# Cross attention as one straight list of jobs over eight units, batch 0 first, with unit 0's context scaled during the tree attention

## The diff under test

The cross attention's jobs become one straight list without a loop, in which the units run 0 to 7, batch 0's four chunks first, and buffers alternate by the unit's parity. The order within a unit is another: `phase(u)` starts unit u's softmax while the last tiles of unit u-1 are finished and unit u+1 is begun, and `close(u)` interleaves the softmax of the last two units. The banks of `out`, `out2`, `turn` and `query` go round three in the order of the list. Unit 0's numerators and inverses are loaded during the tree attention (after item 4's inversion) and multiplied there at the end of the last item. The inversion of the last item's denominators moves into the cross attention (`unpack`), behind unit 0's first norm.

```diff
         core.bo_all = sb("bo_all", [P, D])
         core.tree_cT = sb("tree_ctxT", [P, ND, CH])
+        core.tree_inv = sb("tree_inverse", [P, ND, CH])
+        core.packed = sb("packed", [P, 4 * S // P])
+        core.den_d = scratch("den_d", [B * H, S])
         core.tree_cT_loaded = stack.enter_context(nc.semaphore("tree_ctxT_loaded"))
...
-                invert(j)
-            load_tree_context(core, sp, 0, 0)
+                invert_denominators(core, sp, j)
+                if j == QUADS:
+                    load_tree_context(core, sp, 0, 0)
             for c in range(QC):
                 store(ITEMS - 1, c)
-            invert(ITEMS - 1)
-            sp.wait_ge(inverse_stored.sem, inverse_stored.done(ITEMS - 1))
 
         @block.tensor
         def _(pe):
@@ -925,6 +924,8 @@
                 nc.vector.reciprocal(packed[:], packed[:]).then_inc(inverted.sem, 1)
 
             def at(j, n, more):
+                if not more and n == len(STEPS) + DEN_LAG:
+                    scale_tree_context(nc, core, dve, 0)
                 if n < len(STEPS) and span_of(n)[1]:
...
+                if more and n == len(STEPS) + AHEAD - 1:
                     invert(j)
 
             run(dve, at)
...
 
+def invert_denominators(core, sp, j):
+
+    rows = core.den_d.rearrange("(j h) (e t) -> j (h e) t", h=4, t=4 * core.S // P)
+    sp.wait_ge(core.inverse_stored.sem, core.inverse_stored.part(j, 0))
+    sp.dma_start(core.packed[:], rows[j]).then_inc(core.packed_loaded, 16)
+    sp.wait_ge(core.inverted.sem, core.inverted.done(j))
+    sp.dma_start(core.inverse_d.rearrange("(j h) (e t) -> j (h e) t", h=4, t=4 * core.S // P)[j], core.packed[:])\
+      .then_inc(core.inverse_stored.sem, 16)
+
+
+INVERSE_LOADS = 4
+
+
 def load_tree_context(core, sp, b, c):
 
+    sp.wait_ge(core.inverse_stored.sem, core.inverse_stored.done(b * QUADS + QUADS - 1))
     sp.dma_start(core.tree_cT[:], core.ctxT_d[b * QUADS:(b + 1) * QUADS].rearrange(
         "m p (i t) -> i p m t", t=CH)[c]).then_inc(core.tree_cT_loaded, 16)
+    inverses = core.inverse_d.rearrange("(b m h) (i a t) -> b i h a m t", b=core.B, h=4, a=1, t=CH)
+    for h in range(INVERSE_LOADS):
+        sp.dma_start(core.tree_inv[DH * h:DH * h + DH], inverses[b, c, h].broadcast_to([DH, ND, CH]))\
+          .then_inc(core.tree_inv_loaded, 16)
+
+
+def scale_tree_context(nc, core, dve, u):
+
+    dve.wait_ge(core.tree_cT_loaded, 16 * (u + 1))
+    dve.wait_ge(core.tree_inv_loaded, 16 * INVERSE_LOADS * (u + 1))
+    nc.vector.tensor_tensor(core.tree_cT[:], core.tree_cT[:], core.tree_inv[:], ALU.mult)\
+      .then_inc(core.tree_ctx_scaled, 1)
 
 
...
-        def phase(soft_of, other, end_of_last, next_one, next_of_soft):
...
-            end = [("norm2", o), ("store", o, end_of_last)] if end_of_last is not None else []
-            first = [("out", o, t) for t in range(NT)] if next_one is not None else [None] * NT
-            cap, norm1 = [("cap", o)] if any(first) else [], [("norm1", o)] if any(first) else []
-            load = [("load", s, next_of_soft)] if next_of_soft is not None else []
-            turned = [("turn", o, t) for t in range(NT)] + [("bias", o)] if any(first) else []
-            query = [("query", o, m) for m in range(QUADS)] if any(first) else [None] * QUADS
-            if next_one is None:
-                return [("scores", s, 0), out2[0], ("exp", s, 0), ("scores", s, 1), out2[1], ("exp", s, 1),
-                        ("invert", s, 0), ("scores", s, 2), out2[2], ("exp", s, 2), ("invert", s, 1),
-                        ("scores", s, 3), out2[3], ("exp", s, 3), ("invert", s, 2), ("softT", s, 0)] + end + [
-                            ("weigh", s, 0), ("softT", s, 1), ("invert", s, 3), ("out2", s, 0), ("weigh", s, 1),
-                            ("softT", s, 2), ("out2", s, 1), ("weigh", s, 2), ("softT", s, 3), ("out2", s, 2),
-                            ("weigh", s, 3), ("out2", s, 3), ("norm2", s), ("store", s, end_of_last)]
-            jobs = [("scores", s, 0), out2[0], out2[1], ("exp", s, 0), ("invert", s, 0), ("scores", s, 1), out2[2],
-                    ("softT", s, 0), out2[3], ("exp", s, 1), ("invert", s, 1), ("scores", s, 2)]
-            jobs += end + cap + [("exp", s, 2), ("invert", s, 2), first[0], ("softT", s, 1), first[1], first[2],
-                                 ("weigh", s, 0), first[3], ("softT", s, 2), ("weigh", s, 1)]
-            jobs += load + norm1 + [("scores", s, 3)] + turned + [("weigh", s, 2)]
-            jobs += [("exp", s, 3), query[0], ("invert", s, 3), query[1], ("softT", s, 3), query[2], query[3],
-                     ("weigh", s, 3)] + ([("scale", s)] if load else [])
...
+        def start():
+            return [("scale", 0), ("load", 0), ("cap", 0)] + [("out", 0, t) for t in range(NT)] + [
+                ("norm1", 0), ("unpack",)] + [("turn", 0, t) for t in range(NT)] + [
+                    ("query", 0, 0), ("query", 0, 1), ("load", 1), ("scale", 1), ("query", 0, 2), ("query", 0, 3),
+                    ("cap", 1), ("bias", 0)]
+
+        def phase(u):
+
+
+
+
+
+            jobs = [("scores", u, 0), ("out2", u - 1, 1), ("exp", u, 0), ("softT", u - 1, 3), ("invert", u, 0),
+                    ("out2", u - 1, 2), ("weigh", u - 1, 3), ("scores", u, 1), ("exp", u, 1), ("out2", u - 1, 3),
+                    ("norm2", u - 1), ("store", u - 1), ("invert", u, 1), ("out", u + 1, 0), ("out", u + 1, 1),
+                    ("softT", u, 0), ("out", u + 1, 2), ("weigh", u, 0), ("out", u + 1, 3), ("norm1", u + 1),
+                    ("softT", u, 1), ("out2", u, 0), ("scores", u, 2), ("weigh", u, 1)]
+            jobs += [("turn", u + 1, t) for t in range(NT)]
+            jobs += [("exp", u, 2), ("invert", u, 2), ("scores", u, 3), ("query", u + 1, 0), ("query", u + 1, 1),
+                     ("load", u + 2), ("scale", u + 2), ("query", u + 1, 2), ("exp", u, 3), ("softT", u, 2),
+                     ("invert", u, 3), ("query", u + 1, 3), ("weigh", u, 2), ("cap", u + 2), ("bias", u + 1)]
+            return [job for job in jobs if job[1] >= 0]
+
+        def close(u):
+
+
+            return [("scores", u - 1, 0), ("exp", u - 1, 0), ("out2", u - 2, 1), ("softT", u - 2, 3),
+                    ("invert", u - 1, 0), ("out2", u - 2, 2), ("weigh", u - 2, 3), ("scores", u - 1, 1),
+                    ("out2", u - 2, 3), ("exp", u - 1, 1), ("norm2", u - 2), ("store", u - 2), ("softT", u - 1, 0),
+                    ("invert", u - 1, 1), ("out", u, 0), ("out", u, 1), ("out", u, 2), ("weigh", u - 1, 0),
+                    ("out", u, 3), ("norm1", u), ("softT", u - 1, 1), ("out2", u - 1, 0), ("scores", u - 1, 2),
+                    ("turn", u, 0), ("turn", u, 1), ("turn", u, 2), ("turn", u, 3), ("exp", u - 1, 2),
+                    ("invert", u - 1, 2), ("scores", u - 1, 3), ("query", u, 0), ("query", u, 1), ("exp", u - 1, 3),
+                    ("bias", u), ("query", u, 2), ("softT", u - 1, 2), ("invert", u - 1, 3), ("query", u, 3),
+                    ("weigh", u - 1, 1), ("scores", u, 0), ("scores", u, 1), ("exp", u, 0), ("invert", u, 0),
+                    ("out2", u - 1, 1), ("softT", u - 1, 3), ("weigh", u - 1, 2), ("exp", u, 1), ("scores", u, 2),
+                    ("out2", u - 1, 2), ("invert", u, 1), ("softT", u, 0), ("weigh", u - 1, 3), ("scores", u, 3),
+                    ("exp", u, 2), ("invert", u, 2), ("weigh", u, 0), ("exp", u, 3), ("out2", u - 1, 3),
+                    ("softT", u, 1), ("out2", u, 0), ("invert", u, 3), ("weigh", u, 1), ("softT", u, 2),
+                    ("out2", u, 1), ("weigh", u, 2), ("softT", u, 3), ("out2", u, 2), ("weigh", u, 3),
+                    ("norm2", u - 1), ("store", u - 1), ("out2", u, 3), ("norm2", u), ("store", u)]
 
         assert B == 2 and NT == 4 and QUADS == 4
-        course = Course([
-            ([("load", 0, 0), ("scale", 0), ("cap", 0)] + [("out", 0, t) for t in range(NT)] + [("load", 1, 0), ("norm1", 0)]
-             + [("turn", 0, t) for t in range(NT)] + [("bias", 0)] + [("query", 0, m) for m in range(QUADS)]
-             + [("scale", 1)], 1),
-            (phase(0, 1, None, 0, 1), 1),
-            (phase(1, 0, 0, 1, 1) + phase(0, 1, 0, 1, 2), CHUNKS - 2),
-            (phase(1, 0, CHUNKS - 2, CHUNKS - 1, CHUNKS - 1), 1),
-            (phase(0, 1, CHUNKS - 2, CHUNKS - 1, None), 1),
-            (phase(1, 0, CHUNKS - 1, None, None), 1),
-        ])
-
-        LAST = (len(course.segments) - 1, len(course.segments[-1][0]) - 1)
+        course = start() + [job for u in range(UNITS - 2) for job in phase(u)] + close(UNITS - 1)
...
+        robin = [k for k, job in enumerate(course) if job[0] in ROUND_ROBIN]
+        robin_bank = {k: 5 + n % 3 for n, k in enumerate(robin)}
...
+                if kind == "unpack":
+                    sp.wait_ge(core.numer_stores, B * QUADS * CHUNKS * 32)
+                    invert_denominators(core, sp, B * QUADS - 1)
+                elif kind == "load":
+                    u = job[1]
```

(199 more changed lines are left out.)

94 lines of the change are left out of this document (48 added, 46 removed).

## The program it belongs to

```python
def tree_attention(x, Wp, bp, Wv, Wo):                 # H = 16 heads, depth 5, causal
    paths = sigmoid(x @ Wp + bp)                       # per head 5 numbers for a row
    agree = pq * pk + (1 - pq) * (1 - pk)
    sim = cumprod(agree, -1).sum(-1) / 5               # scores of queries and keys
    attn = softmax(where(causal, sim, -inf))
    return (attn @ V).reshape(B, T, d) @ Wo

def cross(query, ctx, mask, Wq, bq, Wk, bk, Wv, bv, Wo, bo):   # 16 heads of 32, 77 keys
    scores = q @ k.T / sqrt(32); scores = where(mask == 0, -1e9, scores)
    return (softmax(scores) @ v).reshape(B, S, D) @ Wo + bo

# x (2, 2048, 512) f32, ctx (2, 77, 512)
x = layernorm(x + tree_attention(x, ...))
x = layernorm(x + cross(x, ctx, mask, ...))
x = layernorm(x + ffn(x))     # int8-like activations, ternary weights, 512 -> 2048 -> 512
```

## The kernel as it stood

| | |
|---|---|
| time, median of 3 runs | 1806.98 us (1803.02 to 1809.59) |
| time of the profiled execution | 1805.8 us |
| its span in the trace | 1803.6 us |
| PE busy | 1591.4 us (88%) |
| DVE busy | 1368.0 us (76%) |
| ACT busy | 974.7 us (54%) |
| POOL busy | 309.8 us (17%) |
| mean granted clock of TensorE | 0.962 |

### Its profile

The page is one execution under the profiler, slowest core; times in us unless marked ns, Lnnn a source line. Parts: engine busy times, 40 slices in busy tenths (PEclk is TensorE's granted clock), DMA queues, the critical chain, the costliest instruction groups (busy, mean ns, idle before and its releaser), DMA issues. The chain is left out here.

```text
span 1803.6 us, 39761 instructions
## 1 busy us (share of the span) xinstructions
PE 1591.4 (88%) x16225; PEld 856.2 (47%) x16254; DVE 1368.0 (76%) x1556; ACT 974.7 (54%) x1166; POOL 309.8 (17%) x324
## 2 busy tenths in 40 slices
PE   7988759999999999995779988999898769999997
PEld 5766634444444444441354554555444434444443
DVE  2877539999999999995366584675766579999995
ACT  1555549999999999994122322323223244454552
POOL 2211000000000000000122222322311204344344
PEclk9999979999999999997889999998999889999999
DMA  7566382542533425332220321312300135545444
GB/s 246 157 193 187 93 215 70 117 101 52 126 77 83 102 56 132 83 93 53 80 47 28 98 66 32 97 41 58 97 24 1 36 85 120 117 107 119 114 105 85
DMA packets 213372, 171.02 MB, mean 95 GB/s; under 512 B 100043, under 2 KB 173771, under 8 KB 213221
## 3 DMA queue, kind: packets, MB, share of 16 engines
q1 hardware_dynamic: 209381, 156.23, 33.8%
q0 software_dynamic: 3840, 12.59, 2.3%
HBM read 105.33 MB, written 42.47 MB: 82 GB/s over the span
## 5 line engine op out<-in xcount | busy, mean ns | idle before, releaser
L872 ACT ACTIVATE probs<-psum 128x1024 f32<-128x1024 f32 (+3 forms) x640 | 532.2, 914 | 55.4 <-PE psum L810 30.9
L915 DVE TENSOR_TENSOR sums<-sums,probs 128x2048 f32<-128x2048 f32 (+2 forms) x224 | 414.6, 1851 | 20.3 <-ACT probs L872 1.1
L806 PE MATMUL psum<-queryT,keyT 128*32 128x512 f16 (+3 forms) x5120 | 339.6, 349 | 24.8 <-DMA value<-v_d 15.0
L822 PE MATMUL psum<-probs,value 128*32 128x512 f32 (+3 forms) x2560 | 297.3, 529 | 17.4 <-ACT numer L878 15.1
L806 PEld LDWEIGHTS psum<-queryT,keyT 128*32 128x32 f16 x5120 | 151.2, 97 | 221.5 <-issue 103.8
L1512 PE MATMUL psum<-ternaryT,xqT 128*128 128x512 bf16 x1011 | 226.3, 381 | 16.3 <-DMA xqT<-xq 12.8
L1543 ACT ACTIVATE hid<-psum,undo 128x512 f32<-128x512 f32 x128 | 87.4, 684 | 156.9 <-PE psum L1512 156.9
L1512 PEld LDWEIGHTS psum<-ternaryT,xqT 128*128 128x128 bf16 x1024 | 100.4, 98 | 138.4 <-DMA xqT<-xq 13.2
L1275 POOL TENSOR_TENSOR rstd<-moments,eps 128x4 f32<-128x4 f32 x16 | 3.2, 198 | 800.8 <-DVE moments L1327 800.8
L391 PE MATMUL psum<-w_vz,xT 128*128 128x296 f32 x512 | 134.0, 415 | 5.7 <-ACT xT L469 5.7
L1181 PE MATMUL psum<-xw_o,tree_ctxT 128*128 128x512 f32 x256 | 118.7, 614 | 19.3 <-DVE tree_ctxT L1336 19.3
(11 more groups left out here) (116 smaller groups left out, 2106.3 us busy)
## 6 DMA issues: line engine op xcount, KB each, us to landing
keyT<-feat_d SPq DMA_DIRECT2D x128, 128.0 KB, 3.0
queryT<-feat_d SPq DMA_DIRECT2D x64, 256.0 KB, 4.7
xs<-in_x SPq DMA_DIRECT2D x8, 1024.0 KB, 6.3
v_d<-vs SPq DMA_DIRECT2D x32, 256.0 KB, 6.2
feat_d<-featT SPq DMA_DIRECT2D x8, 1024.0 KB, 4.4
value<-v_d SPq DMA_DIRECT2D x32, 256.0 KB, 5.8
ctxT_d<-numer SPq DMA_DIRECT2D x32, 256.0 KB
tree_ctxT<-ctxT_d SPq DMA_DIRECT2D x8, 1024.0 KB, 5.8
```

The lines of the kernel that those rows point to most:

```text
L806: last = nc.tensor.matmul(to[k:k + 32, e, q0:CH], keyT[:, kt // NT, h, keys:keys + 32], queryT[:, qc, h, q0:CH], start=True, stop=not diag ...
L822: last = nc.tensor.matmul(psum[32 * h:32 * h + 32, NUM, q0:CH], value[:, kt // NT, kt % NT, 32 * h:32 * h + 32], probs[n % RING][:, h, q0:CH],
L872: nc.scalar.activation(probs[n % RING][:, 2 * u:2 * u + 2, q0:CH], places(n, u)[:, :, q0:CH], ACT.Exp, scale=1.0 / DEPTH).then_inc(exped.s ...
L915: nc.vector.tensor_tensor(into[:, :, q0:CH], other[:, :, q0:CH], tile[:, :, q0:CH], ALU.add)\
```

## On the chip

Run time went down by 5.2%.

The kernel after takes 1711.31 us (median of 4 runs, 1709.75 to 1714.94) against 1807.1 us before (median of 4 runs measured beside it): a ratio of 0.9475, with a 95% interval of 0.9452 to 0.9498. That is 95.8 us less. The prediction was 1753 us (1736 to 1777), so the direction was right and the gain almost twice as large. The profiled execution's span is 1707.9 us (1803.6 before), its mean granted clock 0.976 (0.962 before).

A forecast was written before the change was run, and what follows sets the result against it. PE was taken to set the cross attention's pace, busy 351 of 390 us, so only its idle time could be won. 17 us for the passage plus 37 (47 of waits less 10 new) make 54: 1807 - 54 = 1753 us, range 1736 to 1777.

The forecast's parts named there:

- Step 1, the passage: Between tree and cross attention: with unit 0 scaled ahead, PE begins at about 841.5 instead of 858.8, about 17 us.
- Step 2, which waits go: PE's waits in the cross attention: the new order removes 47 us, on GpSimd, first norm, ScalarE and in the last units.
- GpSimd's part: PE's waits in the cross attention for GpSimd's scaling of the probabilities: 28 of the 35.0 us go.
- The last two units: End of the cross attention: better filling of its final two units saves 6 us.
- Step 3, new waits: In the cross attention, DVE walks its list in order, so waits newly arising take back 10 us.
- Step 4, "the products themselves stay the same": PE's products in the cross attention: unchanged, so only PE's idle time in and around the stage can be won.
- The prediction's counter-case: Scales in the cross attention: DVE stands until each load lands, six bare 12 us waits cost 72: 1862 us; slower 0.03.

## Looking back

### Why the prediction was wrong: the gain from the order was sized at half, and the products did not stay the same

**The main cause of the gain is the new order of jobs.** It keeps PE supplied, so that a middle unit of the cross attention takes 59.27 us with PE busy throughout, where it took 70.1 us on average (350.35 us for five). The kernel went from 1807.1 to 1711.3 us; 1753 us had been predicted, with 1736 as the lower end of the range. With the loop of the old order written out and nothing else changed it took 1804.6 us, so the straight list as such gives about 3 us. With the batches in turn in the new order it took 1711.1 us, so their order gives nothing. With unit 0's scaling put back behind the tree attention it took 1725.4 us, so that part gives 14 us (17 to 18 by the traces). What is left, some 79 us, is the order within and across the units; this share is a remainder, but one of its placements was tested alone: with the transposes of one tile put back close behind GpSimd's scaling in six units (the kernel with one early transposition) it took 1762.6 us, 51 us more. The new rotation of the banks of `out`, `out2`, `turn` and `query` is part of this remainder and was not run alone. The trace of before leaves it little room: PE's waits there were for data or for the four wide banks that scores and transposes of probabilities share, and only weight loads waited for one of the rotated banks, 0.8 us in all.

**Step 1, the passage: right.** The prediction said that PE could begin the stage 17 us earlier, since the scaling no longer waits for the last item's inverses. The trace shows 841.96 against 858.76, 16.8 us, and the shift stays to the last store.

**Step 2, which waits go: right in kind, too small in size.** The prediction read PE's waits in the cross attention (75.5 us in all beside the passage: 35.0 for GpSimd's scaling of the probabilities, 15.5 for the first norm, 9.0 for ScalarE's copy of the transposes, 16.0 of smaller ones). It let 28, 7 and 6 of the three go, and added 6 for better filled last two units. In the trace of after 14.5 us are left, so 61.0 went: all of the 35.0, 9.7 of the 15.5, 6.9 of the 9.0 and 9.4 of the rest. That is 14 us more than the 47 counted, and half of the miss is GpSimd's part. The last two units were sized right (6.4 us of the 9.4); the other 3.1 was one wait in the loop that the prediction left out. The prediction had both figures for GpSimd's part in hand: about 10 us of other work in between, and a longest single wait of 7.1 us. The first is larger than the second, so there was no reason to leave 7 us standing. The trace of after shows the work, three query products:

```profile
1095.47 10.57 PE L1202 MATMUL psum<-resT,xw_q 128*128 128x512 f32 x24
```

They lie between the scores of tile 3 and the transposes of tile 2. With these transposes ahead of the query products PE waited 6.8 to 7.0 us.

**Step 3, new waits: wrong.** The prediction took 10 us back for waits that VectorE would newly cause, because it walks its list in order. They were a cushion with no row under it. In the five middle units of after PE does not wait once. VectorE does walk the list in order, but it is busy 46.3 of 59.3 us in a unit, and what it waits for (16.8 us in all for the store of an earlier result before it may overwrite the buffer) lies beside PE's path:

```profile
DVE res L1318 <- DMA x_d<-res: 16.8, 6, 2.8
```

**Step 4, "the products themselves stay the same": wrong, and the largest single miss.** The prediction put this term at nothing. Between the first output product and the last store, before and then after (length, PE busy first, granted clock third from the end), the same 3456 products took 17.3 us less of PE's time:

```profile
858.76:1446.41 587.65, 506.36 (x3456) 286.71 (x3456) 365.11 (x503) 155.51 (x160) 137.17 (x72) 0.94 0.19 54
841.96:1351.07 509.11, 489.06 (x3456) 276.01 (x3456) 367.88 (x504) 154.26 (x160) 128.45 (x72) 0.97 0.22 64
```

(The 15.9 us of the whole program, 1591.4 to 1575.5, is less because the trace of before lacks 29 matmul records of the feed-forward, whose stretch reads 333.9 us busy against 335.4.) The five middle units went from 313.8 to 296.3 us. Their granted clock was 0.96 before and is 1.00 after. In the kernel before, right after the wait for a first norm, it looks thus in single microseconds (length, PE busy first, granted clock third from the end), and the 16 transposes behind that wait take 3.52 us:

```profile
1008.00:1009.00 1.00, 0.00 (x0) 0.00 (x0) 0.94 (x2) 0.00 (x0) 0.00 (x0) 1.00 1.07 418
1009.00:1010.00 1.00, 0.31 (x2) 0.32 (x3) 0.99 (x2) 0.00 (x0) 0.00 (x0) 0.76 1.11 365
1010.00:1011.00 1.00, 1.00 (x6) 1.00 (x5) 0.96 (x2) 0.16 (x1) 0.00 (x0) 0.50 1.05 201
...
1013.00:1014.00 1.00, 1.00 (x34) 0.81 (x32) 0.85 (x1) 0.74 (x2) 0.71 (x1) 1.00 0.81 141
...
1009.69 3.52 PE L1210 MATMUL psum<-identity,res 128*128 128x128 f32 x16 [1.71 <-DVE res L1341]
```

In the kernel after the same 16 transposes take 2.06 us, at a clock of 1.00:

```profile
1092.41 2.06 PE L1198 MATMUL psum<-identity,res 128*128 128x128 f32 x16
```

The granted 0.50 and 1.00 are the array's levels of 1.2 and 2.4 GHz. The kernel with one early transposition shows cause and effect: waits of 6.8 us put into six of its phases brought the middle units' clock from 1.00 to 0.95 and PE's busy time from 59.3 us to between 60.8 and 61.1 us a unit. The kernel's time rose by 51.3 us; the new waits are 45.0 of it. The Trainium skill, page "TensorE: Matmul & The Clock Gate", section "What's actually happening", describes the same two levels, the lower one as what idleness leads to and the higher one as what sustained work releases; by that rule the trace agrees, with 0.50 in the rows behind the waits and 1.00 in the units without one.

How much of the gain is clock is settled only in part. For the five middle units a mean clock of 0.96 over 350 us means about 28 us at half clock, some of them idle, so at most about 14 of the 17.5 us of products' time; this is an estimate from the two figures. Over the whole cross attention the records of the single products add up to 518.1 us before and 506.5 after. That is 11.6 of the 17.3 us, and the two kinds of transposes alone, which stood behind the waits, are 14.0 us shorter (93.4 to 79.4). The other 5.7 us is that records of neighbouring products overlap more (17.4 us against 11.7), as fewer gaps part them. The loop's branches have no share that shows: with the old order's loop written out PE was busy 506.1 us in the cross attention, against 506.4 with the loop.

The sum with the measured terms: 16.8 for the passage, 61.0 for PE's waits, 17.3 for PE's products and 0.4 behind the last store make 95.5 of the 95.7 us between the spans; predicted were 17 for the passage, 37 for the waits and nothing for the products. The prediction's counter-case, VectorE standing at each scaling until its load has landed, did not come about: it waited so once, 11.5 us for unit 1, while PE was at work on unit 0.

```profile
DVE tree_ctxT L972 <- DMA tree_inverse<-inverse_d: 11.5, 1, 11.5
```

### What to carry to other kernels

Where one engine paces a stage and works through a list shared with others, compare each of its waits (here 6.8 us, from the end of its last job to the scaled probabilities) with the work of its own that the new list puts in between (here 10.6 us): where the second is larger, take the whole wait off, and add no cushion without a row for it. Waits of TensorE can cost more than they last, since the products behind them can run at the lower clock (here 1.7 us more for a wait of 6.8); if the mean granted clock of a stage is under 1.00 and the change closes its gaps, the busy time shrinks too (here by 17.3 us). A loop written out gave 3 us here, and units taken in another order of batches nothing.

### What the runs showed of the hardware that was not expected

- A wait of PE for 1.71 us, with others shortly before it, was already followed by products at a granted clock of 0.50 (kernel before, 1009 to 1013 us), and one of 6.78 us likewise (the kernel with one early transposition, 1056 to 1062 us). Waits of 1.3 us elsewhere in the kernel before were not: the 16 transposes behind the one at 1022.62 us took 1.97 us. And the same short wait did not cost the same twice: behind a wait of 1.7 us in the last two units eight output products took 5.85 us in the kernel after and 4.83 us in the kernel with one early transposition, against 3.60 to 3.70 us at full clock.
- VectorE and GpSimd hold one another up: of two operations that ran into one another, the one that began second took about as much longer as the first still had to run. In the kernel before, GpSimd's scaling of the probabilities (2.25 us alone) took 4.30 us where VectorE's scaling of the numerators had begun just before it, and VectorE's (2.29 us alone) took 4.26 us where GpSimd's had:

```profile
1018.05 2.34 DVE L1336 TENSOR_TENSOR tree_ctxT<-tree_ctxT,tree_inverse 128x2048 f32<-128x2048 f32 x1 [0.22 <-DVE inv L1364]
1018.19 4.30 POOL L1288 TENSOR_TENSOR soft<-soft,inv 128x1232 f32<-128x1232 f32 x1
...
1022.62 1.97 PE L1224 MATMUL psum<-identity,soft 128*77 128x128 f32 x16 [1.34 <-POOL soft L1288]
...
1160.14 2.25 POOL L1288 TENSOR_TENSOR soft<-soft,inv 128x1232 f32<-128x1232 f32 x1 [0.67 <-DVE inv L1364]
1160.28 4.26 DVE L1336 TENSOR_TENSOR tree_ctxT<-tree_ctxT,tree_inverse 128x2048 f32<-128x2048 f32 x1 [0.22 <-DVE inv L1364]
```

  Before the change this lay on PE's path. Four of GpSimd's scalings took 4.30 to 4.35 us, and PE waited 1.36, 1.34, 1.31 and 5.41 us behind them; with 2.25 us each, about 6 of the 35.0 us on GpSimd would not have been there (an estimate by subtraction). In the kernel after the two scalings no longer meet: VectorE's takes 2.29 us in all eight units, and no scaling of GpSimd takes more than 2.38. So this is a part of what the new order gave; it was not run alone.
- In the kernel after the effect is left in smaller operations. The second step of making the mask's caps took 0.32 us twice, with GpSimd idle, and 2.25 us six times, each begun while a scaling of GpSimd ran; one subtraction of 128x1232 took 5.11 us instead of 1.44, begun 0.7 us after an operation of GpSimd of 4.50 us. An operation of VectorE that reads the scores from PSUM (1099.97 us) ran beside GpSimd's scaling (1100.02 us) and neither was longer, 1.44 and 2.25 us. Behind the long subtraction PE waited 0.4 us for ScalarE, which is the most that these cost.

```profile
L1366 DVE TENSOR_SCALAR cap<-cap x8: 322/2248/2249, 849.1 to 1228.6; 128x308 f32<-128x308 f32 x8
...
L1352 DVE TENSOR_TENSOR soft<-soft,top x32: 1441/1442/5107, 889.1 to 1319.0; 128x1232 f32<-128x1232 f32 x32
```

The Trainium skill, page "GPSIMD Engine Reference", section "1. Specifications", says that GpSimd's interfaces to SBUF are shared with VectorE, with contention where VectorE has two inputs in SBUF or runs in a two-port mode. The subtraction has two such inputs, and the trace agrees for it with 5.11 against 1.44 us.
